# Layer two of a graph network gathers three rows per partition and block instead of four

### Which function is being tuned?

```python
edge_index = jnp.stack([src, dst])
h = jnp.maximum(_layernorm(x, axis=-1), 0.0)
x = x + _L0_gnn_ref(h, edge_index, W_self, b_self, W_neigh, b_neigh)
#   out = h @ W_self.T + b_self
#   neigh = h[col] @ W_neigh.T + b_neigh;  agg = segment_sum(neigh, row)
#   out + agg / max(count, 1)
h = jnp.maximum(_layernorm(x, axis=-1), 0.0)
x = x + _L1_gnn_ref(h, edge_index)
#   norm = deg_inv_sqrt[src] * deg_inv_sqrt[dst]
#   relu(segment_sum(h[src] * norm, dst))
```

### Which lines change?

Layer two draws three times a block: in the first two gathers each of the eight tiles has 32 slots, and in the third each pair of tiles shares 32. To keep a pair together, layer one's tiles are paired j and j+4 instead of 2j and 2j+1, and the second tile's slots 32 to 63 are reversed. The tables are rearranged for layer two beside layer one: a mask on VectorE, 32 small copies inside the chip's memory from SyncE's queue, then joins on VectorE; the degree factors follow with 16 copies issued by ScalarE before layer two. The factors of a block move from VectorE to GpSimd. TensorE's 8 products of 64 partitions a block become 16 of 32 partitions, in two halves with a semaphore between them. Statistics still cover twelve rows (the twelfth is not used); roots, scales and shifts cover eleven.

```diff
+DRAWS = 3
+ROWS1 = BT + DRAWS
+HALF = 32
...
-    COUNT_AT, SUM_AT, READ_AT = 74, 78, 80
-    RUNS_AT = 84
+    RUNS_AT = 73
+    MASK_AT, MOVE_AT, JOIN_AT = 73, 76, 84
+    COUNT_AT, SUM_AT = 87, 90
...
+        def moves():
+            for j in range(PAIRS):
+                for n in range(4):
+                    yield slice(HALF * j, HALF * j + HALF), slice(HALF * n, HALF * n + HALF), j
...
+            def move_links(k):
+                if k == MOVE_AT:
+                    sp.wait_ge(s_held, 1)
+                for n, (to, of, j) in enumerate(moves()):
+                    if MOVE_AT + n // 4 == k:
+                        for t in range(2):
+                            sp.dma_start(moved[to, t, slot_of(of), :], held[of, t, j, :]).then_inc(s_moved, 16)
...
+            def factors(turn, off):
+                i, s, uses = place(1, turn, off)
+                uses = uses + len(range(s, NB, RING[0]))
+                pool.wait_ge(x_loaded[s], uses * 16)
+                pool.wait_ge(gathered[s], landed(1, s, turn, off))
...
+                nc.gpsimd.tensor_tensor(factor[:, s, 0:BT], own(1, s)[:, :, D], own(1, s)[:, :, D], ALU.mult)
+                nc.gpsimd.tensor_tensor(factor[:, s, BT:ROWS1], got(s)[:, 0:DRAWS, D], moved[:, 2, 0:DRAWS, bass.ds(i, 1)
+                                                                                           ].rearrange("p k b -> p (k b)"),
+                                        ALU.mult).then_inc(factored, 1)
             def step(l, turn, off):
                 if l == 0 and there(l, turn, off + 1):
                     last_row(turn, off + 1)
+                if l == 1 and there(l, turn, off + 2):
+                    if first(place(1, turn, off + 2)[0], 1):
+                        pool.wait_ge(s_tab1, 2)
+                    factors(turn, off + 2)
                 gathers(l, turn, off + GATHER_AHEAD)
...
-                for k in range(PAIRS):
+                for k in range((PAIRS, DRAWS)[l]):
                     nc.gpsimd.indirect_dma_start(
...
-                    normalise(1, turn, off + 1, range(0, ROWS - 1))
+                    normalise(1, turn, off + 1, range(0, ROWS1 - 1))
...
             def fast():
+                act.wait_ge(s_disl, 1)
+                for to, of, j in moves():
+                    act.dma_start(moved[to, 2, slot_of(of), :], DISL[of, j, :]).then_inc(s_moved, 16)
                 schedule(1, act, step1)
...
-                for j in range(GT):
-                    for g in range(2):
-                        q = slice(SLOTS * g, SLOTS * g + SLOTS)
-                        last = nc.tensor.matmul(outs1[p][g][:, P * j:P * j + P], SEL[1][q, p, j, :], H[1][q, p, BT + j, :],
-                                                start=False, stop=(j == GT - 1), skip_group_check=True)
+                for half in range(2):
+                    if half:
+                        last.then_inc(s_half, 1)
+                        pe.wait_ge(s_half, i + 1)
+                    for draw, part_of, col in ((0, 0, half), (1, 1, 2 + half), (2, 2, half), (2, 3, 2 + half)):
+                        for g in range(2):
+                            q = slice(HALF * (2 * half + g), HALF * (2 * half + g) + HALF)
+                            last = nc.tensor.matmul(outs1[p][g][:, P * col:P * col + P], SEL[1][q, p, part_of, :],
+                                                    H[1][q, p, BT + draw, :], start=False,
+                                                    stop=(half == 1 and part_of == 3), skip_group_check=True)
                 last.then_inc(agg_ready, 1)
...
+            def hold_links():
+                dve.wait_ge(s_tab, TB)
+                done(V.tensor_scalar(held[:, 2, :, :], DL[:, :, :], float(P), None, ALU.is_lt))
+                V.scalar_tensor_tensor(held[:, 0, :, :], DL[:, :, :], 1.0, held[:, 2, :, :], ALU.add, ALU.mult)
+                V.tensor_tensor(held[:, 1, :, :], SRC[:, :, 0:NB], held[:, 2, :, :], ALU.mult).then_inc(s_held, 1)
...
                 V.tensor_tensor(SEL[l][:, off % HR[l], :, :],
-                                iota_n[:, :].rearrange("p (a n) -> p a n", a=1).to_broadcast([P, PAIRS, P]),
-                                DL[:, bass.ds(i * PAIRS, PAIRS)].rearrange("p (a n) -> p a n", n=1).to_broadcast([P, PAIRS, P]),
+                                iota_n[:, :].rearrange("p (a n) -> p a n", a=1).to_broadcast([P, PAIRS, P])
+                                if l == 0 else iota_2[:, :, :],
+                                (DL, DL1)[l][:, :, bass.ds(i, 1)].to_broadcast([P, PAIRS, P]),
                                 ALU.is_equal).then_inc(sel_ready[l], 1)
-            def factors(turn, off):
...
             def fast():
-                dve.wait_ge(s_disl, 1)
+                dve.wait_ge(s_moved, 16 * 3 * 4 * PAIRS)
+                V.tensor_tensor(moved[:, 2, 2, :], moved[:, 2, 2, :], moved[:, 2, 3, :], ALU.add).then_inc(s_tab1, 1)
                 schedule(1, dve, step1)
```

More of the change, by code:

```diff
@@ L111, in place, with landed @@
         return turn * RING[l] + off, off % RING[l], turn + off // RING[l] + 1
+    def landed(l, s, turn, off):
+        before = 16 * PAIRS * len(range(s, NB, RING[0])) if l else 0
+        return before + 16 * (PAIRS, DRAWS)[l] * place(l, turn, off)[2]
     def there(l, turn, off):
@@ L142, in table_parts @@
     def table_parts(table, banks):
-        for k, (b0, b1) in enumerate(((0, 4), (4, TB))):
+        for k, (n0, n1) in enumerate(((0, 4 * GROUP_BLOCKS), (4 * GROUP_BLOCKS, NB))):
             for a in range(2):
                 q = slice(SLOTS * a, SLOTS * a + SLOTS)
-                yield (table[q, TP // 2 * b0:TP // 2 * b1].rearrange("p (b t) -> p b t", b=b1 - b0),
-                       banks[k][q, 0:TP * (b1 - b0)].rearrange("p (b t a) -> p b t a", b=b1 - b0, a=2)[:, :, :, a])
+                yield (table[q, :, n0:n1].rearrange("p j n -> p n j"),
+                       banks[k][q, 0:BT * (n1 - n0)].rearrange("p (n a j) -> p n a j", a=2, j=PAIRS)[:, :, a, :])
     def either(eng, fast, general):
@@ L204, in gnn @@
         codes2 = sb("codes2", [TP, 2, SLOTS])
[L205 to L208, removed]
+        codeT = sb("codeT", [P, PAIRS, GROUP_BLOCKS], i32)
+        decoded = sb("decoded", [P, 4, PAIRS, GROUP_BLOCKS], i32)
+        picked = sb("picked", [P, 3, PAIRS, GROUP_BLOCKS])
+        fillrow = sb("fillrow", [P, PAIRS, NB])
+        iota_2 = sb("iota_2", [P, PAIRS, P])
         dli = sb("dli", [TP, TB, SLOTS], i32)
@@ L215, in gnn @@
         work = sb("work", [P, TB * EC])
-        SRC = sb("SRC", [P, NT // 2 + max(LOT) * PAIRS], i32)
-        DL = sb("DL", [P, NT // 2])
-        DISL = sb("DISL", [P, NT // 2])
+        SRC = sb("SRC", [P, PAIRS, NB + max(LOT)], i32)
+        DL = sb("DL", [P, PAIRS, NB])
+        DISL = sb("DISL", [P, PAIRS, NB])
+        held = sb("held", [P, 3, PAIRS, NB])
+        moved = sb("moved", [P, 3, PAIRS, NB])
+        joint = sb("joint", [P, 2, NB])
+        DL1 = sb("DL1", [P, PAIRS, NB])
+        SRC1 = sb("SRC1", [P, DRAWS, NB + max(LOT)], i32)
         SLOT = ROWS * XW
@@ L315, in turned, with slot_of @@
             return p_c[:, TP:2 * TP]
+        def moves():
+            for j in range(PAIRS):
+                for n in range(4):
+                    yield slice(HALF * j, HALF * j + HALF), slice(HALF * n, HALF * n + HALF), j
+        def slot_of(of):
+            return (0, 2, 1, 3)[of.start // HALF]
         def product(m):
@@ L343, in gnn @@
         s_pad = sem("table_end_cleared")
+        s_held = sem("links_held")
+        s_half = sem("half_of_products_done")
+        s_moved = sem("links_moved")
+        s_tab1 = sem("second_tables_ready")
         s_sums = sem("row_sums_ready")
@@ L440, in _, with step0 @@
                 load(0, 0, s)
-            schedule(0, sp, lambda turn, off: step(0, turn, off))
+            def move_links(k):
[5 more added lines that the diff above has]
+                            sp.dma_start(moved[to, t, slot_of(of), :], held[of, t, j, :]).then_inc(s_moved, 16)
+            def step0(turn, off):
+                step(0, turn, off)
+                move_links(off)
+            schedule(0, sp, step0)
             for s in range(HR[0]):
@@ L492, in _ @@
                            allow_small_or_imprecise_dtypes=True).then_inc(s_const, 1)
-            nc.gpsimd.iota(fillrow[:, :], pattern=[[BT * P, NB], [2, PAIRS]], base=0, channel_multiplier=BT,
+            nc.gpsimd.iota(fillrow[:, :, :], pattern=[[2, PAIRS], [BT * P, NB]], base=0, channel_multiplier=BT,
                            allow_small_or_imprecise_dtypes=True).then_inc(s_const, 1)
@@ L507, in _ @@
                 window(b)
+            nc.gpsimd.iota(iota_2[:, 0:DRAWS, :], pattern=[[0, DRAWS], [1, P]], base=0, channel_multiplier=0,
+                           allow_small_or_imprecise_dtypes=True).then_inc(s_const, 1)
+            nc.gpsimd.iota(iota_2[:, DRAWS:PAIRS, :], pattern=[[0, 1], [1, P]], base=P, channel_multiplier=0,
```

(109 more changed lines are left out.)

### What does the profiler show before the change?

The page is one execution under the profiler, slowest core; times in us unless marked ns, Lnnn a source line. Parts: engine busy times, 40 slices in busy tenths (PEclk is TensorE's granted clock), DMA queues, the critical chain, the costliest instruction groups (busy, mean ns, idle before and its releaser), DMA issues.

```text
span 1252.9 us, 27299 instructions
## 1 busy us (share of the span) xinstructions
PE 847.4 (68%) x7741; PEld 781.4 (62%) x7838; DVE 1098.3 (88%) x3400; ACT 1092.2 (87%) x2871; POOL 903.8 (72%) x1051
## 2 busy tenths in 40 slices
PE   1479999999999999999989913333434434343333
PEld 1378999999899899998888903333333333333333
DVE  7689989999899999988889548899989999999997
ACT  2479999999999999999989738888988888898887
POOL 4767777777777777777786067777777777777771
PEclk9699999999999999999999955555555555555555
DMA  5336667766666766767665267888888888888884
GB/s 199 116 75 204 209 182 211 212 196 196 210 198 190 212 206 191 205 204 205 183 188 171 88 233 215 247 249 259 274 259 256 257 259 258 257 261 258 262 262 153
DMA packets 83058, 265.35 MB, mean 212 GB/s; under 512 B 19250, under 2 KB 19620, under 8 KB 82948
## 3 DMA queue, kind: packets, MB, share of 16 engines
q1 hardware_dynamic: 57412, 210.46, 53.4%
q0 software_dynamic: 25536, 53.54, 17.1%
HBM read 159.55 MB, written 104.37 MB: 211 GB/s over the span
## 4 chain that ended last, share of the span: by engine, by line
POOL 34%; issue 18%; ACT 17%; DVE 14%; DMA 12%; PE 4%; POOLq 1%; DVEq 0%; ACTq 0%
POOL X L564 30%; ACT work L661 9%; DMA X<-x_table,IDX 7%; DVE ST L1205 4%; DMA X<-in_x,IDX 3%; POOL work L547 2%; POOL work L543 2%; ACT area L676 2%; ACT p_O L661 2%; ACT p_T L661 2%; DVE area L1307 2%; DVE area L1261 1%; ACT area L671 1%; PE p_O L829 1%; DVE p_O L1251 1%
## 5 line engine op out<-in xcount | busy, mean ns | idle before, releaser
L661 ACT ACTIVATE work<-X,shift,scale 128x128 f32<-128x128 f32 x1372 | 563.2, 505 | 1.8 <-DVE shift L1242 1.5
L1205 DVE BATCH_NORM_STATS2 ST<-X 128x6 f32<-128x256 f32 x1176 | 414.4, 416 | 88.9 <-DMA X<-x_table,IDX 44.3
L564 POOL DMA_INDIRECT X<-in_x,IDX x392 | 386.9, 987 | 127.4 <-issue 98.5
L564 POOL DMA_INDIRECT X<-x_table,IDX x392 | 382.6, 976 | 115.5 <-issue 101.2
L883 PE MATMUL p_O<-work 64*128 64x128 f32 x1056 | 137.2, 436 | 223.7 <-ACT work L661 129.8
L883 PEld LDWEIGHTS p_O<-work 64*128 64x128 f32 x1056 | 119.5, 325 | 241.4 <-issue 188.4
L661 ACT ACTIVATE p_O<-X,shift,scale 128x128 f32<-128x128 f32 x528 | 207.8, 445 | 42.2 <-DVE area L1307 41.2
L829 PE MATMUL p_O<-wnT,area 128*128 128x128 f32 x1568 | 217.4, 282 | 0.2 <-DVE area L1261 0.2
L841 PEld LDWEIGHTS p_O<-wsT,area 128*128 128x128 f32 x1568 | 206.3, 192 | 7.5
L841 PE MATMUL p_O<-wsT,area 128*128 128x128 f32 x1568 | 206.9, 275 | 5.1
L829 PEld LDWEIGHTS p_O<-wnT,area 128*128 128x128 f32 x1568 | 192.6, 193 | 0.4 <-DVE area L1261 0.4
(11 more groups left out here) (147 smaller groups left out, 918.9 us busy)
## 6 DMA issues: line engine op xcount, KB each, us to landing
x_table<-area SPq DMA_DIRECT2D x98, 528.0 KB
X<-x_table SPq DMA_DIRECT2D x98, 528.0 KB, 5.6
X<-in_x SPq DMA_DIRECT2D x98, 512.0 KB, 4.5
out_x<-area SPq DMA_DIRECT2D x98, 512.0 KB
X<-in_x,IDX POOLq DMA_INDIRECT x392
X<-x_table,IDX POOLq DMA_INDIRECT x392
es<-in_src SPq DMA_DIRECT2D x1, 488.5 KB, 3.6
ed<-in_dst SPq DMA_DIRECT2D x1, 488.5 KB, 4.4
```

The lines of the kernel that those rows point to most:

```text
L564: nc.gpsimd.indirect_dma_start(got(s)[:, k, 0:w], None, table, bass.IndirectOffsetOnAxis(ap=IDX[:, s, k:k + 1], axis=0)).then_inc(gathered ...
L661: last = nc.scalar.activation(o, row(l, s, r), ACT.Relu, bias=shift[:, s, r:r + 1], scale=scale[:, s, r:r + 1])
L1205: last = V.bn_stats(ST[:, s, r:r + 2, :].rearrange("p r k -> p (r k)"), pair.rearrange("p r c -> p c r"))
```

### What were the times without the change?

| | |
|---|---|
| time, median of 3 | 1254.14 us |
| the profiled execution: its time / its span | 1255.09 us / 1252.9 us |
| busy share of the span: PE, DVE, ACT, POOL | 68%, 88%, 87%, 72% |
| layer one's last operations | at about 722 us |
| layer two's first gather | at 725.66 us |
| mean granted TensorE clock | 0.776 of full speed |

### Did it help?

The edit saved 4.5% of the run time.

The changed kernel takes 1198.75 us (median of 8 runs, 1197.03 to 1202.69) against 1256.35 us (8 runs of the kernel before beside it): a ratio of 0.9546, 95% interval 0.9529 to 0.9564, 57.6 us less. The prediction was 1215 us in 1203 to 1232: faster, as forecast, with too small a gain.

What follows compares the result with a forecast made beforehand. After the change VectorE and the DMA were to bound layer two at 4.7 us a block, gaining 0.46 us x 98 = 45 us, with 6 us given back: 1254 - 45 + 6 = 1215 us, range 1203 to 1232.

Steps and rivals of the forecast that it cites:

- the fourth gather: Layer two: GpSimd's gathers set 5.16 us a block; dropping one takes off 1.26 us, leaving GpSimd about 4.3 us.
- VectorE's stream: Layer two: VectorE, busy 4.73 us a block, loses two factor operations, about 0.15 us, leaving 4.6 us.
- the allowance for DMA: Layer two: DMA at 4.25 us a block, share over 0.9, so some landings are waited for; pace 4.7 us.
- 6 us given back: Table work on VectorE beside layer one, about 4 us; sixteen copies and one add before layer two, about 2 us.
- The rival about TensorE: Layer two: 32-partition products don't overlap, 32 records take about 8 us a block, near 1540 us; slower: chance 0.05.

### Why was the prediction right about the side and wrong about the size?

**The main cause: the fourth gather.** Before the change GpSimd sent four gathers a block at 1.26 us each, which made a block 5.12 us while VectorE had work for less. With the fourth gather left out of the kernel before, and nothing else changed, the time fell from 1256.9 to 1206.9 us and a block to 4.67 us. That is 50 of the 57.6 us, or 46.1 of the 55.2 us by which layer two got shorter. The prediction named this limit and its price, and it was right.

**The new limit: VectorE's stream.** The prediction put it at 4.6 us a block and then went on to 4.7. In the changed kernel VectorE is busy 198.53 of 200 us and a block takes 4.55 us. Each change of VectorE's work moved the time in proportion: its two factor multiplies put back, 4.67 us a block and 1207.6 us; half of one statistics instruction taken off (412 to 273 ns), 4.40 us and 1182.7 us; the whole instruction taken off, 4.21 us and 1165.3 us. So the move of the factors to GpSimd, which looks like a detail, is worth the other 0.12 us a block, 9 us by the medians.

**The step that failed: the allowance for DMA.** The prediction said that at a DMA share over 0.9 some landings would be waited for, and set the pace at 4.7 us where VectorE alone gave 4.6. The share did go to 0.92, and no wait of VectorE for a gather is left in the steady stretch. With still less work on VectorE, the DMA ran at a share of 0.94 and 301 GB/s at 4.21 us a block. The 27.8 us of such waits in 400 us of the kernel before had been the late issue of gathers by a full GpSimd, not a full DMA: with three gathers at an even higher share they vanished. The rows of the 44th block show it, its fourth gather (counted from the start of the layer) and the statistics that wait for it:

```profile
950.51 0.94 POOL L564 DMA_INDIRECT X<-x_table,IDX  x1 [0.31 <-issue]
...
957.33 0.76 DVE L1205 BATCH_NORM_STATS2 ST<-X 128x6 f32<-128x256 f32 x2 [0.44 <-DMA X<-x_table,IDX]
```

They start 5.9 us after that gather left GpSimd; in those 400 us the waits for gathers ended 5.2 to 6.6 us after the block's last one. In the changed kernel the same block's last gather leaves GpSimd 12.0 us before its statistics read it. At least 9.1 us lay between them in the middle 80 blocks, and 8.2 us in the kernel without the last statistics.

Over the middle of layer two the prediction took 5.16 us a block before, and 5.17 was measured over 80 blocks; it forecast 4.7 after, and 4.59 was measured, VectorE's 4.6. (The means over the whole layer, 5.12 and 4.55, are lower since the first blocks come closer together.) The 0.12 us a block that the gain was short of are 12 us over 98 blocks, and the allowance for DMA is nearly all of it.

**The second term that was mis-sized: 6 us given back.** The prediction charged 4 us for the table work on VectorE beside layer one and 2 us for the sixteen copies and one add ahead of layer two. With the 12 us above and these 6, the forecast gain of 39 us (45 less 6) comes to 57, against 57.6 measured. Of the 4 us nothing is seen. The changed kernel was 3.8 us behind before its first table operation (VectorE's reciprocal for the 73rd block of layer one: 548.58 against 544.79 us), where both kernels had done the same work. From there to the last block it took 164.9 us, the kernel before 169.5, and the kernel before without its fourth gather 165.4. Part of the work is moved and not added: what the kernel before does from step 84 on (`RUNS_AT`), the changed kernel does from step 73 on. At the start of layer two there is a real cost, hidden by a gain. In the timeline of the changed kernel, the sixteen copies of the degree factors are issued over 11 us, and VectorE waits for the last of them, not for a row to normalise:

```profile
718.95 10.99 ACTq L796 DMA_DIRECT2D moved<-DISL  x16
...
735.47 0.26 DVE L1484 TENSOR_TENSOR moved<-moved 128x98 f32<-128x98 f32 x1 [14.45 <-DMA moved<-DISL]
...
740.62 3.15 ACT L732 ACTIVATE p_O<-X,shift,scale 128x128 f32<-128x128 f32 x8 [0.59 <-DVE shift L1357]
```

From the first load to the first normalised row it takes 740.62 - 724.79 = 15.8 us; 16.5 us in the kernel before, but 14.0 us in the kernel before without its fourth gather. The difference of the last two, 2.5 us, is what fewer gathers bring at the start, and the copies with their wait, which the changed kernel alone has, are the likely taker of 1.9 us of it; that was read from the traces and not tried by itself. It is about the 2 us charged; what the prediction left out is the 2.5 us on the other side.

**The rival about TensorE.** The prediction's way to a slower kernel was that products of 32 partitions might not overlap, and take 8 us a block. They took 4.21 us for 32 records, twice the 2.08 us for 16, so they overlap as before. (How the 8 us came about the prediction doesn't say; without any overlap 32 records of 435 ns would add up to 13.9 us.) TensorE's busy time rose from 80 to 181 of 200 us and cost nothing that can be told: a kernel with the doubled products, and with the factors on VectorE, took 1207.6 us, one without them 1206.9 us, each known to some 3 us.

**GpSimd looks full and isn't the limit.** In the changed kernel its rows follow one another without a wait for another engine. Three things show that it has room. Just after the start of layer two its two multiplies take 0.21 and 0.20 us and its block 4.0 us (first gathers of two blocks at 744.56 and 748.60 us); later one of the two takes 0.65 to 0.75 us. With half of one of VectorE's statistics instructions taken off, and GpSimd's work left as it was, a block went to 4.40 us. And with both multiplies moved back to VectorE the kernel was slower, not faster. The rows of both engines in the changed kernel show where the time goes:

```profile
1055.24 0.72 DVE L1340 TENSOR_TENSOR work<-iota,DL 128x512 f32<-128x512 f32 x1
...
1055.34 0.66 POOL L608 TENSOR_TENSOR factor<-X,moved 128x3 f32<-128x3 f32 x1
```

GpSimd's multiply of three columns starts under VectorE's 512-column comparison and ends at 1056.00, just after it (1055.96). The Trainium skill, "SBUF — State Buffer", section "SBUF: two separate sides", says that VectorE and GpSimd share one pair of ports, that an operation of VectorE with two inputs in SBUF and one of GpSimd that reads SBUF exclude each other there, and that the one that starts first holds the pair for its whole instruction. By that rule GpSimd's multiply, which starts 0.10 us after the comparison, can't finish before it; the trace agrees: 0.66 us in place of 0.19 to 0.22. The engine with slack is held until it keeps step with the one without.

What is held need not be a multiply. In the kernel with the shortened statistics no multiply of GpSimd fell under the comparison, but one gather of each block did:

```profile
956.32 0.69 DVE L1341 TENSOR_TENSOR work<-iota,DL 128x512 f32<-128x512 f32 x1
...
956.47 1.36 POOL L632 DMA_INDIRECT X<-x_table,IDX  x1 [0.30 <-DVE scale L1351]
```

Between 800 and 1100 us, all 68 gathers that overlapped the comparison (by over 0.05 us) took 1.18 us or more there, and none of the 135 others did. In the kernel before, 19 of 63 took over 1.1 us under the comparison, and none of 169 outside it.

### What carries over to other kernels?

When an engine issues at a fixed beat and waits for nothing but its own issue, taking away one issue is worth its pitch only down to the next engine's stream (here 0.45 of 1.26 us a block), so work out that stream's length first and move small work off it in the same change. A wait for a transfer in the profile can be a late issue; don't add a charge for a busy DMA before a trace shows waits that aren't explained by when the transfer was issued. To find which of two engines that both look full sets the pace, take a known time off one of them and leave the other as it is: here VectorE's nanoseconds came back one for one.

### What did the runs show of the hardware that was not expected?

TensorE's granted clock stood at 0.50, the 1.2 GHz level, from 800 to 1150 us in every kernel, although its records cover 181 of 200 us in the changed kernel and 196 of 200 us in the one without the last statistics; in layer one of the changed kernel, 289 of 300 us were covered at 0.99. What makes the difference was not tried.

A gather on GpSimd that wasn't held by the comparison took 0.94 to 1.06 us, most of them 0.94 to 0.95, and 0.30 us of issue, whether the DMA share was 0.87 or 0.92. And the sixteen copies of 32 partitions x 392 bytes took 0.69 us each to issue from ScalarE's queue (10.99 us / 16), and the 32 like ones from SyncE's queue 0.59 us (their median), where SyncE issued a store of 512 KB in 0.35 us: a small copy isn't cheaper to issue than a large store.
